# Dealing filler matmuls evenly over the attention items of a five-block kernel, with two banks for the units and one for PV and tails

### What does this kernel compute?

```python
# block 4: latents = layernorm(x) (8, 32, 512), context (8, 512, 512)
hidden = concatenate([context, latents], axis=1)            # 544 keys
q = (latents @ Wq).reshape(b, 32, 4, 8, 128)                # 32 heads, 4 key-value heads
k = (hidden @ Wk).reshape(b, 544, 4, 128)
v = (hidden @ Wv).reshape(b, 544, 4, 128)
attn = softmax(einsum('bqhgd,bkhd->bhgqk', q, k) * scale)
out = einsum('bhgqk,bkhd->bqhgd', attn, v).reshape(b, 32, 4096) @ Wo
# block 5: h = layernorm(x) (256, 512)
ffn = silu(h @ ffn_gate.T) * (h @ ffn_up.T) @ ffn_down.T    # inner width 1248
# plus a local part from h @ up_w.T and h @ gate_w.T
```

### What does the change do?

Filler work is cut into 208 steps of three matmuls of 512 columns or six of 256 (16 for the query halves, 160 for the units, 32 for the heads), and item `n` does the steps from `(13n + 6) // 4` on, that is 3 or 4 steps in every item. Units and query halves alternate between banks 5 and 6. PV and the tail of the transposes use bank 7 alone; the tail is transposed after the scores and has a semaphore of its own. The scores come right behind the transposes in all items. The points at which ACT and DVE split context and output weights are dealt anew. In the feed-forward ACT casts the gate weights before the first token tile, and DVE splits them before that tile too.

```diff
-SPAN = NITEM + 1
-UNITS0 = LATE_Q
-PANELS0 = UNITS0 + (B - RING) * SPAN
+USTEP0 = 4 * LATE_Q
+HSTEP0 = USTEP0 + 4 * (B - RING) * NITEM
+STEPS = HSTEP0 + NH
+SPLIT_AT = {2: (CSEQ[RING], 0, 2), 3: (CSEQ[RING], 2, 4),
+            **{10 * (b - RING) - 4 + 2 * k: (CSEQ[b], k, k + 1) for b in range(RING + 1, B) for k in range(4)}}
+PANEL_AT = dict(enumerate((33, 35, 37, 39, 41, 43, 45, 47, 50, 51, 52, 53, 53, 54, 54, 55,
+                           55, 56, 56, 57, 57, 58, 58, 59, 59, 60, 60, 60, 61, 61, 62, 62)))
+def first_step(n):
+    return 0 if n == 0 else min((13 * n + 6) // 4, STEPS)
...
+        def filled(n):
+            ended = [s for s in range(first_step(n - 1) + 2 if n else 0, first_step(n) + 2) if s % 4 == 3 and s < HSTEP0]
+            return ended[0] // 4 if ended else None
+        def fill_bank(index):
+            return 5 + index % 2
...                                     # ACT, item
+                act.wait_ge(pt_tail_ready, n + 1)
                 for part in (0, 2):
                     ins = act.activation(pT_hi[g % 2][part * S:(part + 1) * S, CT, cols],
-                                         ps[0:S, 6 + g % 2, 256 + r * P:256 + (r + 1) * P], ACT.Copy)
+                                         ps[0:S, 7, 256 + r * P:256 + (r + 1) * P], ACT.Copy)
                 ins.then_inc(pt_tail, 1)
+                if filled_query(n) is not None:
+                    query_half(c, h, fill_bank(h))
+                if filled_unit(n) is not None:
+                    unit_of(filled_unit(n), fill_bank(filled_unit(n)))
...                                     # ACT, feed-forward
-            tokens_hi(4, 0)
             for i, (src, dst) in enumerate(((fg, fg_hi), (fu, fu_hi))):
                 act.wait_ge(w5_in[1 + i], 16)
                 for k in range(KT):
                     act.activation(dst[:, k], src[:, k], ACT.Copy, scale=WS).then_inc(w5_hi, 1)
+                if i == 0:
+                    tokens_hi(4, 0)
...                                     # DVE, item: the row maximum comes before the unit in all items
                 if more:
                     row_max(n + 2, r)
+                if filled_query(n) is not None:
+                    query_half(c, h, fill_bank(h))
+                if filled_unit(n) is not None:
+                    unit_of(filled_unit(n), fill_bank(filled_unit(n)))
...                                     # DVE, feed-forward
+            ffn_lo(0, fg, fg_hi, fg_lo, range(1, KT))
             tokens5_lo(0)
-            ffn_lo(0, fg, fg_hi, fg_lo, range(1, KT))
             ffn_lo(1, fu, fu_hi, fu_lo, range(0, 1))
             add_wo(1)
+            ffn_lo(1, fu, fu_hi, fu_lo, range(1, 2))
             tokens5_lo(1)
-            ffn_lo(1, fu, fu_hi, fu_lo, range(1, KT))
+            ffn_lo(1, fu, fu_hi, fu_lo, range(2, KT))
...                                     # PE
-            pe.sem_inc(ot_lo, 2)
+            def fill_unit(step):
+                u, k = EARLY + (step - USTEP0) // 4, step % 4
+                if u % NITEM == 0 and k == 0:
+                    pe.wait_ge(lo_done, KT * (CSEQ[u // NITEM] + 1))
+                if k == 0 and u < EARLY + 2:
+                    pe.wait_ge(qp_lo, 2 * NPANEL - 1 + u - EARLY)
+                elif k == 0:
+                    pe.wait_ge(unit_lo, u - 1)
+                context_unit(u, fill_bank(u), range(k, k + 1))
...                                     # PE, item
-                if r == 0:
-                    pe.wait_ge(ot_lo, b * NKV + (g + 1))
                 for c in range(CT):
-                    pe.transpose(ps[:, 4, c * P:(c + 1) * P], prob[r][:, c * P:(c + 1) * P], ident)
-                pe.transpose(ps[0:S, 6 + g % 2, 256 + r * P:256 + (r + 1) * P], prob[r][:, CTX:KVL], ident)\
-                  .then_inc(pt_ready, 1)
-                if r == 1:
-                    score_ahead(n)
...                                     # query half, unit, score_ahead if r == 0, heads
+                    last = pe.transpose(ps[:, 4, c * P:(c + 1) * P], prob[r][:, c * P:(c + 1) * P], ident)
+                last.then_inc(pt_ready, 1)
+                score_ahead(n)
+                if r == 0 and n:
+                    pe.wait_ge(ot_lo, b * NKV + g)
+                pe.transpose(ps[0:S, 7, 256 + r * P:256 + (r + 1) * P], prob[r][:, CTX:KVL], ident)\
+                  .then_inc(pt_tail_ready, 1)
+                for step in steps_of(n):
+                    if step < USTEP0:
+                        fill_query(step)
+                    elif step < HSTEP0:
+                        fill_unit(step)
+                    else:
+                        fill_head(step)
                 if r:
                     pe.wait_ge(pt_lo, n + 2)
```

More of the change, by code:

```diff
@@ L366, in program @@
         pt_tail = sem("pt_tail")
+        pt_tail_ready = sem("pt_tail_ready")
         pt_lo = sem("pt_lo")
@@ L406, in o0_dst, with steps_of, filled_query, filled_unit @@
             return pairs.rearrange("p g (t i q) -> p g t i q", t=NT, i=P // S)[:, :, :, i, :]
[L408 to L424, removed]
+        def steps_of(n):
+            return range(first_step(n), first_step(n + 1))
+        def filled(n):
+            ended = [s for s in range(first_step(n - 1) + 2 if n else 0, first_step(n) + 2) if s % 4 == 3 and s < HSTEP0]
+            return ended[0] // 4 if ended else None
+        def filled_query(n):
+            j = filled(n)
+            return divmod(2 * (NPANEL - 2) + j, 2) if j is not None and j < LATE_Q else None
+        def filled_unit(n):
+            j = filled(n)
+            return EARLY + j - LATE_Q if j is not None and j >= LATE_Q else None
+        def fill_bank(index):
+            return 5 + index % 2
         def panel_chunks(n):
@@ L912, in item @@
                    .then_inc(pt_hi, 1)
+                act.wait_ge(pt_tail_ready, n + 1)
                 for part in (0, 2):
                     ins = act.activation(pT_hi[g % 2][part * S:(part + 1) * S, CT, cols],
-                                         ps[0:S, 6 + g % 2, 256 + r * P:256 + (r + 1) * P], ACT.Copy)
+                                         ps[0:S, 7, 256 + r * P:256 + (r + 1) * P], ACT.Copy)
                 ins.then_inc(pt_tail, 1)
+                if filled_query(n) is not None:
+                    c, h = filled_query(n)
+                    query_half(c, h, fill_bank(h))
+                if filled_unit(n) is not None:
+                    unit_of(filled_unit(n), fill_bank(filled_unit(n)))
+                    if filled_unit(n) % NITEM == 2:
+                        latent_keys_hi(filled_unit(n) // NITEM)
                 if n in SPLIT_AT:
                     split_hi_of(SPLIT_AT[n][0], range(*SPLIT_AT[n][1:]))
[L919 to L924, removed]
                 for chunk in panel_chunks(n):
@@ L931, in item @@
                     act.activation(o_hi[:, g * GR:(g + 1) * GR, b * S:(b + 1) * S],
-                                   ps[:, 6 + g % 2, 0:256].rearrange("p (h q) -> p h q", h=GR),
+                                   ps[:, 7, 0:256].rearrange("p (h q) -> p h q", h=GR),
                                    ACT.Copy, scale=1.0 / PS).then_inc(ot_hi, 1)
@@ L1329, in item @@
                 dve.wait_ge(pt_tail, n + 1)
-                dve.tensor_tensor(pT_hi[g % 2][S:2 * S, CT, cols], ps[0:S, 6 + g % 2, 256 + r * P:256 + (r + 1) * P],
+                dve.tensor_tensor(pT_hi[g % 2][S:2 * S, CT, cols], ps[0:S, 7, 256 + r * P:256 + (r + 1) * P],
                                   pT_hi[g % 2][0:S, CT, cols], ALU.subtract).then_inc(pt_lo, 1)
[L1332 to L1337, removed]
+                if filled_unit(n) is not None and filled_unit(n) % NITEM == 2:
+                    latent_keys_lo(filled_unit(n) // NITEM)
                 if more:
                     row_max(n + 2, r)
+                if filled_query(n) is not None:
+                    c, h = filled_query(n)
+                    query_half(c, h, fill_bank(h))
+                if filled_unit(n) is not None:
+                    unit_of(filled_unit(n), fill_bank(filled_unit(n)))
                 if n in SPLIT_AT:
                     split_lo_of(SPLIT_AT[n][0], range(*SPLIT_AT[n][1:]))
[L1342 to L1345, removed]
                 chunks = panel_chunks(n)
@@ L1718, in _, with query_half @@
                 r.then_inc(lat_ready, 1)
-            def query_half(c, i, bank):
+            def query_half(c, i, bank, parts=range(4)):
                 u = half_of(QSEQ[c])
-                for a in range(2):
-                    for k in range(KT):
+                for part in parts:
+                    a = part // 2
+                    for k in range(2 * (part % 2), 2 * (part % 2) + 2):
                         cols = slice((2 * i + a) * HD, (2 * i + a + 1) * HD)
@@ L1727, in query_half, with fill_query, fill_head @@
                                   split_lo[u][:, k, cols], xT_hi[:, k], xT_lo[:, k], k == 0, k == KT - 1)
-                r.then_inc(qp_ready, 1)
+                if 3 in parts:
```

(21 more changed lines are left out.)

### What does the profiler show before the change?

How to read it: one execution, slowest core, us unless ns; L and a number is a source line. 1 busy time by engine, 2 the same in 40 slices (tenths; PEclk the granted TensorE clock), 3 DMA queues, 4 the chain that set the end, 5 groups by cost and what they waited for, 6 DMA issues and landing times.

```text
span 611.1 us, 11461 instructions
## 1 busy us (share of the span) xinstructions
PE 562.7 (92%) x4584; PEld 350.7 (57%) x4584; DVE 409.0 (67%) x863; ACT 335.0 (55%) x719; POOL 127.9 (21%) x158
## 2 busy tenths in 40 slices
PE   4879899999988998999999998999988999969997
PEld 4338555555536887655555565555555555568543
DVE  4667886877845576766667666677788874487325
ACT  3864765546544566566556565567668854515200
POOL 1520410676630001111111111111112220300000
PEclk9979989999999999999999999999999999989999
DMA  7996020020022363211020200204232103590000
GB/s 276 387 387 240 28 71 2 2 71 1 3 69 70 104 205 126 70 36 42 1 76 1 76 1 2 74 1 145 69 103 86 55 1 146 227 365 11 0 1 34
DMA packets 28211, 55.98 MB, mean 92 GB/s; under 512 B 2080, under 2 KB 5408, under 8 KB 28032
## 3 DMA queue, kind: packets, MB, share of 16 engines
q1 hardware_dynamic: 27584, 55.26, 26.4%
q10 hardware_dynamic: 576, 0.01, 0.0%
HBM read 53.95 MB, written 0.52 MB: 89 GB/s over the span
## 4 chain that ended last, share of the span: by engine, by line
PE 61%; DVE 21%; ACT 9%; DMA 4%; issue 2%; POOL 1%; SPq 1%; POOLq 0%; DVEq 0%
PE ps L1500 16%; PE ps L1502 15%; PE ps L1501 15%; PE ps L1783 3%; PE ps L1676 3%; DVE mem L1223 3%; DVE mem L1298 3%; DMA mem<-in_ctx 2%; ACT mem L888 2%; DVE mem L1327 2%; DVE mem L1036 2%; DVE mem L1393 2%; PE ps L1888 2%; DVE mem L1046 2%; ACT mem L911 1%
## 5 line engine op out<-in xcount | busy, mean ns | idle before, releaser
L1500 PE MATMUL ps<-mem 128*128 128x512 f16 (+4 forms) x880 | 273.9, 317 | 20.7 <-DVE mem L1330 9.1
L1501 PE MATMUL ps<-mem 128*128 128x512 f16 (+4 forms) x880 | 276.8, 316 | 0.0
L1502 PE MATMUL ps<-mem 128*128 128x512 f16 (+4 forms) x880 | 269.8, 316 | 0.0
L1500 PEld LDWEIGHTS ps<-mem 128*128 128x128 f16 (+1 forms) x880 | 86.4, 98 | 90.6 <-DVE mem L1330 22.6
L1502 PEld LDWEIGHTS ps<-mem 128*128 128x128 f16 (+1 forms) x880 | 86.4, 98 | 55.3
L1501 PEld LDWEIGHTS ps<-mem 128*128 128x128 f16 (+1 forms) x880 | 85.8, 98 | 49.4 <-issue 1.0
L626 POOL TENSOR_SCALAR mem<-mem 128x544 f32<-128x544 f32 x64 | 48.7, 761 | 275.5 <-DVE mem L1306 275.5
L888 ACT ACTIVATE mem<-ps,mem 128x544 f32<-128x544 f32 x64 | 45.7, 713 | 56.3 <-DVE mem L1301 56.1
L668 ACT ACTIVATE mem<-ps 128x512 f16<-128x512 f32 x64 | 38.1, 595 | 59.4 <-PE ps L1502 58.9
L1046 DVE SCALAR_TENSOR_TENSOR mem<-ps,mem 128x512 f16<-128x512 f32 x64 | 43.9, 686 | 36.0 <-ACT mem L668 35.9
L1327 DVE TENSOR_TENSOR mem<-ps,mem 128x512 f16<-128x512 f32 x64 | 44.2, 691 | 16.0 <-ACT mem L911 15.9
(11 more groups left out here) (175 smaller groups left out, 647.8 us busy)
## 6 DMA issues: line engine op xcount, KB each, us to landing
mem<-in_wo SPq DMA_DIRECT2D x9, 1024.0 KB, 5.3
mem<-in_ctxT SPq DMA_DIRECT2D x8, 1024.0 KB, 6.2
mem<-in_wq SPq DMA_DIRECT2D x8, 1024.0 KB, 5.3
mem<-in_ctx SPq DMA_DIRECT2D x7, 1024.0 KB, 14.9
mem<-in_ffn_gate SPq DMA_DIRECT2D x1, 2496.0 KB, 8.8
mem<-in_ffn_up SPq DMA_DIRECT2D x1, 2496.0 KB, 14.4
mem<-in_ffn_down SPq DMA_DIRECT2D x1, 2304.0 KB, 9.3
mem<-in_wq SPq DMA_DIRECT2D x1, 2048.0 KB, 15.9
```

What stands on the lines that cost most here:

```text
L1500: pe.matmul(dst, l_hi, r_hi, start=first, stop=False)
L1501: pe.matmul(dst, l_hi, r_lo, start=False, stop=False)
L1502: return pe.matmul(dst, l_lo, r_hi, start=False, stop=last)
```

### What were the times without the change?

| | value |
|---|---|
| median of 3 runs | 612.37 us (611.93 to 614.07) |
| profiled execution, time / span | 612.85 us / 611.1 us |
| PE busy | 562.7 us (92%), 4584 matmuls |
| DVE busy | 409.0 us (67%) |
| ACT busy | 335.0 us (55%) |
| POOL busy | 127.9 us (21%) |
| chain that ended last | PE 61%, DVE 21%, ACT 9%, DMA 4% |
| items of the attention | from 231.6 us (first transpose) to 512.3 us (last matmul of PV) |

### Faster or slower?

Faster: a run takes 3.8% less time than it did.

| | before | after |
|---|---|---|
| median | 612.82 us (611.93 to 614.07, 4 runs) | 589.21 us (588.57 to 591.61, 4 runs) |
| profiled span | 611.1 us | 588.0 us |
| stretch ahead of the items | 231.6 us | 231.9 us |
| the 64 items | 280.7 us | 262.4 us |
| stretch behind the items | 98.8 us | 93.7 us |

The ratio is 0.9621, 95% interval 0.9587 to 0.9654: 23.6 us faster. The last three rows are read from the two traces, from the first transpose of an item to the end of the last PV matmul. So 18.3 us came from the items and 5.1 us from what follows; the 0.3 us ahead of them is code that the change doesn't touch.

A forecast was written before the change was run, and what follows sets the result against it. TensorE was taken to bound the kernel where the change acts. The sum was 612.4 - 11 + 1 - 3.5 - 1 = 597.9, say 598 us, with a range of 590 to 606 us.

The forecast's parts named there:

- I expect 11 of the 14.6 us back: Attention stage: 3 or 4 quarters of filler per item and two banks recover 11 of TensorE's 14.6 us visible idle time.
- Items whose filler is too short: Attention: a batch's last unit in halves and items with two output heads cannot cover the DVE chain, 9.1 us in 11 waits.
- one bank as the remainder: Attention: the other idle time comes from one bank serving all units; two let a unit start before the last is read.
- I charge 1 us: Attention: the tail shares a bank with PV, so every second item waits until PV is read; cost 1 us.
- The way to the slower side: Attention's shared bank: `ot_lo` 0.6 us late at each of 32 groups costs 19 us, about 616 us; slower had chance 0.06.
- 3.5 us for shorter waits: Feed-forward: splitting weights before tokens shrinks TensorE's waits for gate weights (1.47 us) and second tile (2.80 us), about 3.5 us back.
- 1 us for the clock: Feed-forward: four transposes after the pause took 1.11 us at a low clock; a shorter pause avoids that, another 1 us back.

### Why the prediction missed the size

The kernel went from 612.82 us to 589.21 us, 23.6 us less. **The main cause is the second bank for filler, and the even dealing that it makes possible.** The 64 items fell from 280.7 us to 262.4 us, and kernels with one part at a time split the 18.3 us as follows:

| step, from the kernel before | items, us | difference |
|---|---|---|
| kernel before | 280.7 | |
| new order within an item alone | 277.5 | -3.2 |
| and PV and tails in one bank | 283.4 | +5.9 |
| and two banks for units and query halves | 269.8 | -13.6 |
| and even dealing: the kernel after | 262.4 | -7.4 |
| even dealing, but one fill bank | 320.6 | +58.2 to the kernel after |

Each step is measured in this order; in another order they would share differently, as the last row shows. All kernels below the first row also have the new feed-forward, which doesn't touch the items: with the old feed-forward put back alone the items took 262.4 us as well.

The same can be read from PE's pauses, that is from how much later a matmul starts behind the one before than it does back to back (us, in the 64 items):

| pause ahead of | before | new order | + one bank for PV and tails | + two fill banks | after |
|---|---|---|---|---|---|
| the first filler of an item | 5.0 | 8.7 | 8.5 | 1.8 | 0 |
| the tail transpose | 0 | 0 | 6.6 | 2.5 | 0.9 |
| PV, in the items with two steps of filler | 11.0 | 7.3 | 7.2 | 4.8 | 0.5 |

**Direction: right; mechanism: right in the main.** The forecast was faster, at 598 us with a range of 590 to 606 us. No matmul was added or removed, PE was what bound the items, and the gain is PE's idle time. The measured time lies 0.8 us below the range. Which part of the change gives most was seen the wrong way round, as told below.

**"I expect 11 of the 14.6 us back": the step that failed, in size.** The forecast took PE's visible idle time in the attention, 14.6 us, as what there was to gain, and expected 11 us of it back, less 1 us for the shared bank. The items gave back 18.3 us. Of the 14.6 us, 1.6 us lie ahead of the first item, where the change does nothing; in the items 12.9 us were visible. Of these 11.6 us went, so the 11 us were nearly right for what the profile shows as idle. What was missing are 6.7 us of pauses that are hidden: against the sum of back-to-back distances of their matmuls the items took 19.9 us too long, and 1.6 us afterwards, since each pause is shortened in the profile by the modelled end of the matmul before it. The rest of the 8.3 us by which the items beat the forecast is the 1 us charged and 0.6 us of visible idle. (The Trainium skill, "Perfetto Trace Analysis", section "Identifying the Most-Contended Engine", warns that the share of matmul busy time is not a good measure of how close a kernel is to the best possible. This case agrees, with 11.6 us visible of 18.3 us that went. The page's reason is that pipelined instructions look smaller in the trace; here they are shown longer than the distance of their starts, 0.38 us against 0.216 us.)

**"Items whose filler is too short" as the main source, one bank as the remainder: half right.** The 11.0 us ahead of PV in the kernel before do lie in the twelve items with two steps of filler. But the new order took 3.7 us of them away, and the second fill bank another 2.4 us, with the filler dealt as before. With that old dealing and all the rest of the change the kernel took 596.8 us, so the dealing is worth 7.6 us, 1.8 us of it in two waits for context splits; the single fill bank was the dearer fault at 13.6 us in the items. 6.7 us of these are the wait of a unit for the readout of the one before, 0.31 us each in most odd items, of which the profile shows less than half as idle. The rest goes with a chain through ACT: with one bank ACT read a unit out in the item that made it, and its exponential and the copy of the next transposes came late, 1.9 us behind the first transpose instead of 0.64 us in the item looked at, and 1.67 us instead of 0.98 us over all odd items. The profile names this wait after DVE's operation on the tail, the same as the wait of a short item, so the 9.1 us that the forecast blamed on short fillers held the work of both. What the second bank would give with the readout left in the same item was not tried.

**"I charge 1 us" for the shared bank of PV and tails: about right for the kernel as changed, not in general.** There the tail transpose waits once, 0.5 us. With the old dealing it waits six times, 1.6 us, and with one fill bank too ten times, 4.0 us. In that last kernel the shared bank costs 5.9 us in the items (611.85 us against 605.60 us in all with the two banks in turn). The way to the slower side, 0.6 us in each of 32 groups, did not come.

**The feed-forward, 3.5 us for shorter waits and 1 us for the clock: right.** The stretch behind the items fell from 98.8 to 93.7 us, and with the old order of weights alone put back the kernel took 594.99 us, 5.8 us more. The wait for the gate weights, 1.47 us, is gone and the one for the second token tile fell from 2.80 to 0.45 us; up to the transposes of that tile this gave 3.9 us. Behind them the kernel took 1.2 us less. That is the clock's part, net of a wait for the token halves of 0.22 us before and 0.83 us after, which is 0.83 us with the old order put back as well. The granted clock is 0.83 in a stretch of 10 us with the old order, in both kernels that have it, after PE had waited 1.5 and 2.8 us; it is 1.00 with the new one. The transposes' 1.11 us were a sign of it and not its measure: with the old order put back they took 0.66 us, and the low clock came about 2 us later. The Trainium skill, "TensorE: Matmul & The Clock Gate", section "What's actually happening", says that the chip sets this clock by how busy TensorE has been recently; the traces agree, 0.83 with the long pauses and 1.00 with pauses of 0.45 and 0.83 us.

### What carries over to other kernels?

Work out an engine's idle time from the distance between back-to-back starts, not from busy time, where ends are modelled: here 12.9 us were visible in the items and 19.9 us were there. A second output bank for filler work can be worth more than the profile's waits for the bank show. Here it took away 6.7 us of direct waits, mostly hidden, and another 6.9 us elsewhere: it let ACT and DVE read a unit out one item later, so that the urgent copy of the transposes came earlier. Cutting work into finer, evenly dealt pieces needs that slack first: with one bank and even dealing the kernel was 5.5% slower than before, with two banks the even dealing gained 7.6 us.

### What was not expected of the hardware?

The modelled ends of matmuls hid 6.7 of the 18.3 us that the items gave back. And two pauses of PE of 1.5 and 2.8 us, 4 us apart, went with a fall of its clock to the lower level for a while: in both kernels that have them, and in this part of none of the five that have not. Matmuls of the kernel before behind the second pause (start, length):

```profile
541.55 0.31 PE L1501 MATMUL ps<-mem 128*128 128x128 f16 x1
541.66 0.31 PE L1502 MATMUL ps<-mem 128*128 128x128 f16 x1
...
544.09 0.22 PE L1501 MATMUL ps<-mem 128*128 128x128 f16 x1
544.14 0.22 PE L1502 MATMUL ps<-mem 128*128 128x128 f16 x1
```

The distance of two starts is 0.11 us at first, the level of 1.2 GHz, and 0.05 to 0.06 us later, that of 2.4 GHz; the mean over the 10 us is the granted 0.83. With pauses of 0.45 and 0.83 us in the kernel after, the same stretch was granted 1.00. Which of the two pauses brings the fall was not tried.
